# Attention turns: the order of two score groups and two product groups on TensorE

**Profile.** The page is one execution under the profiler, slowest core; times in us unless marked ns, Lnnn a source line. Parts: engine busy times, 40 slices in busy tenths (PEclk is TensorE's granted clock), DMA queues, the critical chain, the costliest instruction groups (busy, mean ns, idle before and its releaser), DMA issues. The chain is left out here.

```text
span 352.1 us, 4509 instructions; the slowest of 8 cores (340.6 to 352.1 us)
## 1 busy us (share of the span) xinstructions
PE 317.7 (90%) x1451; PEld 132.0 (37%) x1451; DVE 238.7 (68%) x536; ACT 240.0 (68%) x308; POOL 128.4 (36%) x124
## 2 busy tenths in 40 slices
PE   6696599996999999998899999999997999799696
PEld 2352022321232232231122333323443997454285
DVE  3874758764476666778867878893678377775833
ACT  2650989994799999989999998894776004404510
POOL 0143556664445665433443434332443011001400
PEclk9885589999699999999999999999999899989979
DMA  6575778853000010010000000000000000000000
GB/s 128 144 164 147 179 197 289 226 135 85 26 32 21 10 32 31 0 32 30 1 32 30 26 5 31 27 6 0 0 2 0 0 3 0 0 2 1 0 2 30
DMA packets 17785, 18.50 MB, mean 53 GB/s; under 512 B 2401, under 2 KB 14178, under 8 KB 17762
## 3 DMA queue, kind: packets, MB, share of 16 engines
q1 hardware_dynamic: 17762, 18.21, 19.1%
HBM read 13.23 MB, written 4.98 MB: 52 GB/s over the span
## 5 line engine op out<-in xcount | busy, mean ns | idle before, releaser
L680 POOL TENSOR_TENSOR r_m<-r_m,r_l 128x512 f32<-128x512 f32 x64 | 81.6, 1276 | 106.0 <-ACT r_l L820 106.0
L820 ACT ACTIVATE r_l<-r_l 128x1536 f32<-128x1536 f32 (+2 forms) x65 | 94.5, 1456 | 0.0
L843 DVE COPY r_m<-ps_second 128x512 f32<-128x512 f32 x64 | 44.3, 691 | 44.5 <-PE ps_second L707 40.2
L739 PE MATMUL ps_g<-r_m,kv 128*64 128x512 f32 x256 | 70.7, 631 | 0.0
L739 PE MATMUL ps_g<-r_l,kv 128*64 128x512 f32 x256 | 70.6, 630 | 0.0
L805 ACT ACTIVATE r_l<-ps_l 128x1024 f32<-128x1024 f32 x64 | 64.6, 1009 | 2.0 <-PE ps_l L707 2.0
L811 ACT ACTIVATE r_l<-r_l 128x512 f32<-128x512 f32 x64 | 40.3, 629 | 25.1 <-DVE r_l L851 24.9
L882 DVE TENSOR_TENSOR r_m<-r_l,ps_first 128x512 f32<-128x512 f32 x64 | 43.7, 683 | 5.9 <-ACT r_l L820 5.8
L851 DVE TENSOR_TENSOR r_l<-r_m,ps_first 128x512 f32<-128x512 f32 x64 | 44.0, 687 | 2.2
L707 PE MATMUL ps_first<-qk_st 64*128 64x512 bf16 x64 | 25.5, 399 | 13.0 <-DVE r_m L882 5.5
L1215 POOL TENSOR_TENSOR b_r<-b_r 128x512 f32<-128x512 f32 x15 | 15.8, 1051 | 52.1 <-ACT b_r L1203 52.1
(11 more groups left out here) (167 smaller groups left out, 328.7 us busy)
## 6 DMA issues: line engine op xcount, KB each, us to landing
rq_rep<-rq_scr SPq DMA_DIRECT2D x16, 256.0 KB, 3.1
qk_st<-qk_scr SPq DMA_DIRECT2D x3, 512.0 KB, 8.2
qk_scr<-parts SPq DMA_DIRECT2D x2, 672.0 KB, 4.4
qk_st<-qk_scr SPq DMA_DIRECT2D x1, 1024.0 KB, 7.8
qk_st<-qk_scr SPq DMA_DIRECT2D x6, 128.0 KB, 2.5
qk_st<-qk_scr SPq DMA_DIRECT2D x3, 256.0 KB, 3.9
qk_scr<-parts SPq DMA_DIRECT2D x2, 384.0 KB, 9.6
qk_scr<-parts SPq DMA_DIRECT2D x3, 224.0 KB, 5.7
```

Of the source, the lines that this page charges most:

```text
L680: nc.gpsimd.tensor_tensor(r, r, product[:, k % L_SLOTS, :], ALU.mult).then_inc(first_inverted, 1)
L739: last = nc.tensor.matmul(ps_g[a * KV:(a + 1) * KV, n % 2, :], kv[:, hp, a, j, :], r[:, a, :], start=j == 0, stop=j == SEQ_TILES - 1)
L820: nc.scalar.activation(r, r, ACT.Exp, scale=-1.0).then_inc(inverted, 1)
L843: nc.vector.tensor_copy(r_m[:, k % M_SLOTS, 0, :], ps_second[:]).then_inc(second_copied, 1)
```

**Starting point.**

| what | value |
|---|---|
| time, median of 3 | 348.89 us (347.29 to 349.61) |
| span of the profiled execution, slowest core | 352.1 us |
| TensorE busy | 317.7 us (90%) |
| VectorE, ScalarE busy | 238.7 and 240.0 us (68% each) |
| GpSimd busy | 128.4 us (36%) |
| TensorE busy from 100 to 160 us | 60.0 us, granted clock 1.00 |
| end of L882 to the start of the even scores that waited for it (165.33 to 165.47) | 0.14 us |
| start of the odd scores to the logarithm that waited for it (154.92 to 155.35) | 0.43 us |
| scores to the scores behind them, at granted clock 0.5 (33.44 to 33.82) | 0.38 us |
| scores to the products behind them, at granted clock 0.5 (41.22 to 41.76) | 0.54 us |

**Reference program.**

```python
q, k = elu(q) + 1, elu(k) + 1
attn_num = einsum('bhid,bhjd->bhij', rope(q), rope(k))
attn_denom = einsum('bhid,bhjd->bhij', q, k)
out = einsum('bhij,bhjd->bhid', attn_num / attn_denom, v)
return out.reshape(B, N, D) @ w_out + b_out
```

**Modification.** In turn k, TensorE's list was: products of the even tile of turn k-2, scores of the odd tile of turn k+1, products of the odd tile of turn k-2, scores of the even tile of turn k+2, projection. Now both groups of products stand ahead of both groups of scores. Nothing else changes.

```diff
                 if k >= LAG:
                     use_m(k - LAG)
+                    use_l(k - LAG)
                 if -1 <= k < len(TURNS) - 1:
                     l_score(k + 1)
-                if k >= LAG:
-                    use_l(k - LAG)
                 if k + M_BANKS < len(TURNS):
                     m_score(k + M_BANKS)
                 if k < 0 or k >= len(TURNS):
                     continue
```

**Forecast.** The prediction took a four-engine loop of 6.38 us in two turns to bound attention. Its terms, 3.1 us and about 1 us, summed to 4 us slower, a little less where the switch saves more, giving 352.3 us, range 347 to 358.

**After the run.** Slower: a run takes 0.64% more time than it did.

The kernel with the change takes 1.0064 times as long as before, 95% interval 1.0038 to 1.0091 (medians 352.3 and 350.0 us, 20 runs each). That is about 2.2 us slower, under one per cent. In some executions the cores of a die show a lower granted clock and take longer; the ratios in this document leave such runs out, the medians take all runs.

What follows compares the result with a forecast made beforehand.

Steps and rivals of the forecast that it cites:

- The loop takes 6.38 us in two turns: In attention, a chain through four engines from one exponential to another two turns later: 3.19 us a turn against 3.08.
- 28 turns with one projection tile cost 0.11 us each, 3.1 us: Some 28 attention turns carrying one projection tile were each to be 0.11 us slower, 3.1 us together.
- Turns with two tiles cost nothing: In twelve attention turns with two projection tiles, the four-engine chain (3.30) and TensorE's old list (3.31) were taken as equal.
- Turns with layer norm and routing cost about 1 us: In a dozen attention turns with this work on VectorE, its product comes late, no slack remains: about 1 us more.
- The sum, 4 us: All attention turns together were to be 4 us slower, a little less where the saved switch gives more.
- TensorE's list of a turn gets 0.1 to 0.2 us shorter: In attention, one switch from scores to products and one back fall away, leaving TensorE's list about 2.9 us a turn.
- The other side: the ring never closes, 342 us: Odd scores' reader has spare time, TensorE's shorter list sets 40 attention turns, 0.17 us less each: 342 us; faster 0.11.

**Why the prediction was right.**

The predicted time, 352.3 us, is the measured median, and lies in the stated range of 347 to 358 us. That it agrees to the tenth is luck: the forecast was 3.4 us above a time before of 348.9, and measured were about 2.2 us above 350.0. The largest chance, 0.50, was on slower and 0.39 on a change within 1%, and the measured 0.64% slower is within 1%. The main cause is the one predicted. Putting the odd scores behind both groups of products closes a ring through four engines that spans two turns: exponential, VectorE's product of the inverse and the other head's scores, which frees their bank, even scores, projection, both groups of products, odd scores, logarithm, exponential. It needs 6.26 us for two turns, where TensorE's list needed 3.08 us a turn before; attention grows from 193.9 to 198.3 us on a core that waits for no transfer. With the projection alone moved out of the ring, and nothing else, four turns fell from 12.57 to 11.75 us, 12.32 being the time before.

Point by point:

- *The loop takes 6.38 us in two turns.* Measured 6.26. The hand-over to TensorE was 0.06 us shorter than taken (0.82 instead of 0.88), the products 0.08 shorter (1.87 instead of 1.95), the logarithm 0.02 longer.
- *28 turns with one projection tile cost 0.11 us each, 3.1 us.* This term was too large: with 3.14 us a turn instead of 3.19 it is about 0.06 us each; the 24 turns from 9 to 33 cost 1.6 us together.
- *Turns with two tiles cost nothing.* Nearly: turns 49 to 61 cost 0.6 us more than before.
- *Turns with layer norm and routing cost about 1 us.* Turns 33 to 49 cost 0.7 us, not evenly: +0.45, -0.47, +0.11 and +0.63 us in their four groups of four.
- *The sum, 4 us.* Attention gives 4.4 (the last two turns gave 0.2 back). But the sum left out the first turns: 1 to 9 alone cost 1.7 us on the same core, of it 0.87 us in turns 5 to 9, on every core. In turns 5 to 9, of which two have a projection tile, the ring without it is 5.84 and with it 6.26 us for two turns, 12.1 us for four, which is what they took; before they went at ScalarE's pace, 11.23 us. That is 2.81 us a turn, where the prediction took ScalarE's three instructions to need 2.92, so that even the ring without a projection tile was longer than two such turns. Two errors of about 1.5 us cancelled.
- *TensorE's list of a turn gets 0.1 to 0.2 us shorter.* It got 0.25 us shorter (3.08 to 2.83), 0.10 in the scores and 0.15 in the products, and the ring kept it from shortening two turns together.
- *The other side: the ring never closes, 342 us.* It closed. What a shorter list is worth was seen when the odd scores were put ahead of the grouped products: attention took 188.6 us, 5.3 less than before, and the kernel 0.9861 of before.

The step that failed without showing in the time is that a microsecond of attention is a microsecond of the slowest core: attention grew by 4.4 us, the time by 2.2. In the profile of before, the slowest core was the one whose VectorE waited longest, 4.7 us, for a transfer: that of the rotated queries of round 2 into rq_rep, which is issued behind the weight loads. With this transfer issued ahead of them in both orders, no core lost time in the turns where it had been late, and the change cost 3.55 us by the medians (3.2 by the ratios). Slower turns leave such a transfer more time, which would hide a part of the cost; but the difference between 3.55 and 2.2 us is within the noise, and in one of two profiles of the changed kernel four cores still lost 1.2 to 4.4 us, so how much is hidden stays open. What separates 3.55 from the 4.1 us between the attention medians of those two kernels was not isolated either. For the same work, the time behind the start of the last exponential ranges from 106 to 113 us among the cores of all profiles, and the time ahead of the first full one from 36 to 43 us.

The Trainium skill (Perfetto Trace Analysis, Optimization Strategy) says that a gap which repeats on the engine that should be full can mean too few buffers for the next tile. The trace agrees as to the bank: the even scores waited 13.9 us in sum for the product that frees ps_first, their bank (5.5 before). Whether another bank would loosen the ring was not tried.

**What to carry to other kernels.**

Before you reorder an engine that is busy all the time, write down for each instruction that moves who waits for its result and what it waits for itself, and follow that round until it comes back to the same instruction some turns later; its length divided by those turns is a floor for the turn, however short the engine's list becomes. Group like instructions, but put what another engine waits for ahead of what nobody waits for: here the same grouping was worth -5.3 or +4.4 us of attention, by the place of one group of scores, and -3.7 us with those scores left behind it and the projection moved out of the ring. And read a small difference from undisturbed stretches of each core, since the slowest core may have been waiting for something else.

**What was not expected of the hardware.**

The order of the kinds of matmul has a price. At granted clock 1.00 odd scores followed by even scores take 0.22 us where scores followed by products take 0.32. The two groups of products take 0.91 and 0.96 us one behind the other, where each took 1.01 with scores behind it. Two changes of kind fewer in a turn saved 0.25 us of TensorE's list. The same transfer, in the same program, was in time on four cores and held VectorE up for 1.5 to 4.7 us on the others, and which cores it held up changed from one profile to the next. The core that stood still longest, with TensorE idle for 3.63 us, showed a granted clock of 0.50 for some 6 us and lost 6.1 us by a wait of 4.7.
